# Attention inside a macaron block: the probability products in two bursts of four key tiles per unit in place of four bursts of two

## The chip, the cores and the metric

The kernel runs on one core of one Trainium2 chip. The metric is the device time of one execution in microseconds (us); lower is better. The engines are named as the profile names them: PE (matrix products), PEld (its weight loads), DVE (vector), ACT (scalar, activations), POOL (general) and SP (issues DMAs).

## The reference

The block takes x of 8 batches of 512 rows with 256 columns and adds three things one after the other. All arithmetic is in float32.

```
x = x + 0.5 * ffn(layernorm(x))      # mixture of 8 experts, the best 2 per row
x = x + attn(layernorm(x))           # 16 heads of 16 columns, 512 keys, biases
x = x + 0.5 * ffn(layernorm(x))      # the same experts again

attn:  q, k, v = split(x @ W_qkv + b_qkv)          # per head
       p = softmax(q k^T / sqrt(16))
       out = (p v) @ W_out + b_out
ffn:   h = relu(x @ W1[e]);  y = h @ W2[e];  sum of the two best experts, weighted
```

The change lies in the product p v of the attention.

## The kernel before

The program has three stages: the first mixture of experts, the attention, the second mixture. Each engine has its own instruction stream, written out by hand, and semaphores order the streams against each other. Nothing is scheduled automatically: an engine does its instructions in the order of the text and waits where the text says so. The attention takes roughly the span from 560 to 1200 us.

**Units.** The attention of batch b is cut into two units, (b, 0) and (b, 1), each with 8 of the 16 heads. There are 16 units. A unit has 32 steps s. In step s, PE makes one 128x512 tile of scores (L843) for four heads of key tile m = s // 4, ACT takes its exponential out of PSUM into `probs` (L891; the trace prints this buffer as `w2s`, whose memory it shares). Two PSUM banks take the scores in turn, so score s waits for exponential s-2 (`s_exp`, L840). `probs` is a ring of 16 tiles, so exponential s waits until the product that read tile s-16 is done (`s_pv`, L890).

**Maxima of the next unit.** The softmax subtracts a row maximum, which is found one unit ahead. Tile t of the next unit's scores is made in step s = t - 3 (L780, `maxima(s + LEAD)`; the first three before step 0). DVE reduces two tiles at a time (L941, reduction j takes tiles 2j and 2j+1), from four PSUM banks, so an even tile t waits for reduction t/2 - 2 (L820). At the unit's end PE transposes the 16 reductions (L872), ACT negates them (L909) and writes them by two DMAs into a row of the next unit's `qst` (L913). The next unit's first score waits for that row (`s_mrow`, L830).

**Probability products.** `pe_pv(m)` (L783) multiplies the four probability tiles of key tile m with `vs` (L791), four heads side by side in 17 columns each of the array, and sums four key tiles in one PSUM bank. Products 0 to 3 make the first four heads of the unit, 4 to 7 the other four. ACT copies each sum out (`heads_copy`, L884); product 4 waits for the first copy. PE transposes the copies back (`pe_heads`, L799), and DVE divides by the sums (L924, L927).

**Order of units.** One turn is: unit (b-1, 1), preparation of batch b+1 (layer norm, QKV, and SP's reload of `qst` and `kst`), projection of batch b-1, unit (b, 0). So unit (b, 0) is followed at once by unit (b, 1), while after a unit (b, 1) there is other PE work. Turns 1 to 3 and 4 to 6 are two passes of a loop (L1052). In units (b, 1) DVE also takes statistics for batch b+2 (`early`), and after them normalises its rows (L307). In units (b, 0) from b = 1 on, the engines also do the second mixture's routing of batch b-1 (`routed`): DVE normalises rows after reduction 5, PE transposes them in steps 13 and 16, makes the logits in step 20 (L342) and the ranks in step 27; DVE picks the best two experts after reductions 11 to 14. The last unit, (7, 1), has no maxima beside its scores.

Of the kernel before, what the change touches and what calls it, by code (L numbers as in the profile page):

```python
# [31 lines left out]
def macaron_kernel(nc, x_in, w_qkv, b_qkv, w_out, b_out, w_gate, w1, w2, out):  # L32
# [30 lines left out]
    with ExitStack() as ctx:  # L63
# [255 lines left out]
        def pe_norm(eng, n, b, xn, chunks=range(DC), banks=(0, 1)):  # L319
            eng.wait_ge(n.xn, TPB * b + TPB)  # L320
            for c in chunks:
                for i in range(TPB):
                    mm = nc.tensor.transpose(ps[:, banks[c], i * P:(i + 1) * P], xn[:, i, c * P:(c + 1) * P],  # L323
                                             ident[:])
                mm.then_inc(n.tp, 1)

        def act_norm(eng, n, b, bank=0):
            eng.wait_ge(n.tp, 2 * b + 1)
            nc.scalar.copy(xT[:, 0, :], ps[:, bank, :]).then_inc(n.ev0, 1)
# [26 lines left out]
        def act_route(eng, r, b):  # L356
            eng.wait_ge(r.gap, b + 1)
            nc.scalar.activation(gexp[:], gap[:], ACT.Exp).then_inc(r.exp, 1)
# [414 lines left out]
        def live_b(b, n):  # L773

            return b >= n if isinstance(b, int) else True


        def pe_max_tile(b, c, u3, s):
            pair, par, qt = s // 8, s % 2, (s % 8) // 2
            return nc.tensor.matmul(ps[:, s % 4, :], qst[:, u3, pair, qt * P:(qt + 1) * P],  # L780
                                    kst[:, u3, 2 * pair + par, :], start=True, stop=True)

        def pe_pv(eng, b, c, m):  # L783
            g, kt = m // 4, m % 4
            U8 = 8 * (2 * b + c)
            eng.wait_ge(s_exp, 4 * (U8 + m) + 4)
            if kt == 0 and (g or c or live_b(b, 1)):
                eng.wait_ge(s_oev, 2 * (2 * b + c) + g)
            for hh in range(4):
                h = c * HU + 4 * g + hh  # L790
                mm = nc.tensor.matmul(ps[32 * hh:32 * hh + VW, O_BANK, :], vs[:, vbuf(b), kt, h, :],  # L791
                                      probs[:, (4 * m + hh) % 16, :], start=(kt == 0), stop=(kt == 3))
            mm.then_inc(s_pv, 1)

        def pe_heads(eng, n, slot_):

            eng.wait_ge(s_oev, n + 1)
            for qt in range(TPB):
                mm = nc.tensor.transpose(ps[:, T_BANK, qt * P:(qt + 1) * P], osb[:, slot_, qt * P:(qt + 1) * P],  # L799
                                         ident[:])  # L800
            mm.then_inc(s_otr, 1)

        LEAD = 3
        PV_STEPS = (10, 18, 26)

        def pe_unit(eng, b, c, nxt, routed=None):


            U = None if b is None else 2 * b + c
            if nxt is not None:  # L810
                nb, ncx, nu4 = nxt
                NU = 2 * nb + ncx
                eng.wait_ge(s_ld[ncx], LOADS * nb + LOADS)

            def maxima(t):
                if nxt is None or t >= 32:
                    return
                if t % 2 == 0 and (t >= 4 or ncx or live_b(nb, 1)):

                    eng.wait_ge(s_red, 16 * NU + t // 2 - 1)  # L820
                if t == 3 and (ncx or live_b(nb, 1)):
                    eng.wait_ge(s_mev, NU)
                mm = pe_max_tile(nb, ncx, nu4, t)
                if t % 2 == 1:
                    mm.then_inc(s_mm, 1)

            for t in range(LEAD):
                maxima(t)
            if b is not None:
                eng.wait_ge(s_mrow[c], 32 * b + 32)  # L830
                if c == 0:
                    eng.wait_ge(s_vs, 2 * b + 2)
                    if not (isinstance(b, int) and b == 0):
                        eng.wait_ge(s_x2, 2 * b)
            for s in range(32):
                maxima(s + LEAD)
                if b is None:
                    continue
                if s >= 2 or c or live_b(b, 1):
                    eng.wait_ge(s_exp, 32 * U + s - 1)  # L840
                g, kt, hh = s // 16, (s % 16) // 4, s % 4
                pair, par = 2 * g + hh // 2, hh % 2
                nc.tensor.matmul(ps[:, 4 + s % 2, :], kst[:, ubuf(b, c), 2 * pair + par, kt * P:(kt + 1) * P],  # L843
                                 qst[:, ubuf(b, c), pair, :], start=True, stop=True).then_inc(s_sc, 1)
                if s in PV_STEPS:
                    pe_pv(eng, b, c, s // 4 - 2)
                    pe_pv(eng, b, c, s // 4 - 1)
                if s == 14 and c:

                    eng.wait_ge(s_at, 2 * U - 1)  # L850
                    pe_heads(eng, 2 * U - 1, 1)
                if routed is not None:

                    if s == 13:
                        eng.wait_ge(s_at, 2 * U)
                        pe_norm(eng, r1.norm, routed, xn_p, chunks=(0,), banks=(7, 7))
                    if s == 16:
                        eng.wait_ge(r1.norm.ev0, routed + 1)
                        pe_norm(eng, r1.norm, routed, xn_p, chunks=(1,), banks=(7, 7))
                    if s == 20:  # L860
                        pe_logits(eng, r1, routed)
                    if s == 27:
                        pe_ranks(eng, r1, routed)
                if s == 30:
                    if routed is not None:
                        eng.wait_ge(r1.slot, NSLOT * routed + 6)
                    if c or live_b(b, 1):
                        eng.wait_ge(s_at, 2 * U)
                    pe_heads(eng, 2 * U, 0)
            if nxt is not None:  # L870
                eng.wait_ge(s_red, 16 * NU + 16)
                nc.tensor.transpose(ps[0:32, M_BANK, 0:P], mx[:], ident[:]).then_inc(s_mtr, 1)  # L872
            if b is not None:
                for m in (6, 7):
                    pe_pv(eng, b, c, m)

        def act_unit(eng, b, c, nxt, routed=None):
            U = None if b is None else 2 * b + c

            def heads_copy(g):  # L880
                eng.wait_ge(s_pv, 8 * U + 4 * g + 4)
                if not (isinstance(U, int) and 2 * U + g < 2):
                    eng.wait_ge(s_otr, 2 * U + g - 1)
                nc.scalar.copy(osb[:, g, :], ps[:, O_BANK, :]).then_inc(s_oev, 1)  # L884

            if b is not None:
                for s in range(32):
                    eng.wait_ge(s_sc, 32 * U + s + 1)
                    if s >= 16 or c or live_b(b, 1):
                        eng.wait_ge(s_pv, 8 * U + s // 4 - 3)  # L890
                    nc.scalar.activation(probs[:, s % 16, :], ps[:, 4 + s % 2, :], ACT.Exp, scale=LOGIT_SCALE  # L891
                                         ).then_inc(s_exp, 1)
                    if s == 24:
                        heads_copy(0)
                    if routed is not None and s == 14:
                        act_norm(eng, r1.norm, routed, bank=7)
                    if routed is not None and s == 24:
                        act_route(eng, r1, routed)
            if nxt is not None:
                nb, ncx, nu4 = nxt  # L900
                NU = 2 * nb + ncx
                eng.wait_ge(s_mtr, NU + 1)
                if live_b(nb, 1) or ncx:

                    if ncx:
                        eng.wait_ge(s_mrow[0], 32 * nb + 32)
                    else:
                        eng.wait_ge(s_mrow[1], 32 * nb)
                nc.scalar.activation(mT[:], ps[0:32, M_BANK, 0:P], ACT.Copy, scale=-1.0).then_inc(s_mev, 1)  # L909
                eng.wait_ge(s_mev, NU + 1)  # L910
                for par in range(2):
                    r = 64 * par + 3 * DH
                    eng.dma_start(qst[r:r + 1, nu4, :, :].bitcast(F32), mT[16 * par:16 * par + 16, :].bitcast(F32)  # L913
                                  ).then_inc(s_mrow[ncx], 16)
            if b is not None:
                heads_copy(1)
# [110 lines left out]
        def vbuf(b):  # L1027
            return b % 3 if isinstance(b, int) else modulo[id(b)]

        def ubuf(b, c):  # L1030
            return (2 * vbuf(b) + c) % 3
# [334 lines left out]
```

## Time and profile before

| | |
|---|---|
| time before, median of 3 runs | 1571.88 us (1570.37 to 1573.79) |
| the profiled execution's own time | 1574.05 us |
| span of the profiled execution | 1572.3 us |
| PE busy, share of the span | 81% |
| DVE busy | 50% |
| ACT busy | 31% |
| mean granted PE clock | 0.945 of 2.4 GHz |

The span is the time from the first to the last instruction; 1.75 us of the profiled execution lie around it. A busy share is an average over three stages with different limits, so what the change is worth must be read from the units of the attention.

### The profile page before, as it was taken

To read this page: it belongs to the slowest core of one execution; us is meant where nothing else is said; L and a number is where in the kernel's file an instruction comes from. 1 tells how busy PE (TensorE), PEld (TensorE's weight loads), DVE (VectorE), ACT (ScalarE), POOL (GpSimd) and SP (SyncE) were. 2 spreads that over 40 slices of the span, in tenths; PEclk is the share of its full clock that TensorE was granted. 3 is DMA by queue.
4 is the path that set the end of the run, shared out by engine and by line. 5 is a ranking of instruction groups with operands and counts; after the bars stand their busy time and mean duration, and the time that the engine had idled before them with its cause. 6 is when DMAs were issued, how large, how long until landed. Compare 5 with 4: busy or idle time off the path is not lost.

```text
span 1572.3 us, 24531 instructions
## 1 busy us (share of the span) xinstructions
PE 1279.1 (81%) x5748; PEld 801.7 (51%) x5749; DVE 782.1 (50%) x2041; ACT 488.4 (31%) x929; POOL 415.9 (26%) x329
## 2 busy tenths in 40 slices
PE   3431499999994589989898989898896099999996
PEld 3431266666662244545454545454443066676664
DVE  6543133333332556677666666767652333333332
ACT  0000122222220045454545454545553022222221
POOL 3555333333332000011111020202020323333333
PEclk9999999999996589999999999999988599999998
DMA  2368344444432743434343434334101434434442
GB/s 94 128 173 264 87 68 63 66 64 64 64 54 54 120 95 55 95 96 95 96 95 98 95 83 82 90 82 97 45 28 41 144 62 64 64 64 64 65 64 37
DMA packets 104771, 132.04 MB, mean 84 GB/s; under 512 B 16304, under 2 KB 77744, under 8 KB 104624
## 3 DMA queue, kind: packets, MB, share of 16 engines
q1 hardware_dynamic: 75936, 94.34, 25.0%
q0 software_dynamic: 27456, 36.46, 14.5%
q8 instruction: 35, 0.57, 0.2%
q10 hardware_dynamic: 1296, 0.27, 0.1%
q14 instruction: 48, 0.39, 0.1%
HBM read 70.82 MB, written 63.87 MB: 86 GB/s over the span
## 4 chain that ended last, share of the span: by engine, by line
PE 53%; issue 17%; DMA 12%; DVE 9%; POOL 4%; SPq 4%; ACT 1%; DVEq 0%; ACTq 0%; POOLq 0%
PE ps L570 16%; PE ps L588 15%; DMA w2s<-in_L_ffn_W 5%; PE ps L579 4%; POOL xs_lists L440 3%; DVE mx L941 3%; PE ps L731 3%; PE ps L843 3%; DMA xs_lists<-parts,slot 2%; PE ps L561 2%; PE ps L791 2%; PE ps L780 2%; PE ps L1004 2%; DVE parts L307 1%; DMA xs_lists<-pad_rows 1%
## 5 line engine op out<-in xcount | busy, mean ns | idle before, releaser
L941 DVE TENSOR_REDUCE mx<-ps 128x2 f32<-128x1024 f32 x256 | 308.0, 1220 | 107.5 <-PE ps L780 105.5
L891 ACT ACTIVATE w2s<-ps 128x512 f32<-128x512 f32 x512 | 287.6, 598 | 224.6 <-PE ps L843 215.3
L780 PE MATMUL ps<-kst,qst 128*128 128x512 f32 x512 | 230.2, 467 | 59.4 <-DVE mx L941 22.6
L570 PE MATMUL ps<-w1s,xT 128*128 x576 | 275.4, 601 | 0.4 <-issue 0.3
L588 PE MATMUL ps<-w2s,osb 128*128 x1152 | 272.2, 379 | 0.0
L843 PE MATMUL ps<-qst,kst 128*128 128x512 f32 x512 | 227.5, 449 | 8.7 <-ACT w2s L891 7.0
L588 PEld LDWEIGHTS ps<-w2s,osb 128*128 128x128 f32 x1152 | 207.8, 190 | 22.4
L613 DVE COPY osb<-ps 128x512 f32<-128x512 f32 x144 | 99.6, 692 | 192.2 <-PE ps L579 192.2
L440 POOL DMA_INDIRECT xs_lists<-parts,slot x128 | 125.6, 981 | 242.8 <-DVE slot L433 155.4
L780 PEld LDWEIGHTS ps<-kst,qst 128*128 128x128 f32 x512 | 102.4, 205 | 157.3 <-DVE mx L941 79.4
L652 POOL DMA_INDIRECT out<-attn,tidx x72 | 111.9, 1555 | 210.5 <-DMA out<-attn,tidx 182.3
L652 POOL DMA_INDIRECT x_after_ffn<-attn,tidx x72 | 111.5, 1548 | 204.2 <-DMA x_after_ffn<-attn,tidx 173.7
L599 ACT COPY xT<-ps 128x256 f32<-128x256 f32 x144 | 53.6, 372 | 331.7 <-PE ps L561 331.6
L623 DVE TENSOR_SCALAR attn<-ps,wrow 128x256 f32<-128x256 f32 x144 | 69.6, 484 | 162.6 <-PE ps L588 162.6
L604 ACT ACTIVATE parts<-ps 128x512 f32<-128x512 f32 x144 | 86.1, 598 | 202.7 <-PE ps L570 202.7
L317 POOL TENSOR_TENSOR rstd<-veps,mhalf 128x4 f32<-128x4 f32 x24 | 24.8, 1033 | 469.5 <-DVE veps L292 469.4
L843 PEld LDWEIGHTS ps<-qst,kst 128*128 128x128 f32 x512 | 100.5, 197 | 80.2 <-ACT w2s L891 63.1
L570 PEld LDWEIGHTS ps<-w1s,xT 128*128 128x128 f32 x576 | 99.7, 193 | 71.5 <-issue 71.4
L791 PE MATMUL ps<-w2s,vs 128*17 128x512 f32 x1024 | 124.0, 602 | 0.2
L561 PE MATMUL ps<-ident,parts 128*128 128x128 f32 x288 | 56.5, 279 | 74.2 <-DMA parts<-xs_lists 74.2
L579 PEld LDWEIGHTS ps<-ident,parts 128*128 128x128 f32 x576 | 72.0, 141 | 75.1 <-issue 74.9
L323 PE MATMUL ps<-ident,parts 128*128 128x128 f32 x192 | 37.2, 347 | 82.3 <-DVE parts L307 81.6
(127 smaller groups left out, 1022.3 us busy)
## 6 DMA issues: line engine op xcount, KB each, us to landing
parts<-xs_lists SPq DMA_DIRECT2D x144, 130.0 KB, 2.1
qk_parts<-parts SPq DMA_DIRECT2D x64, 256.0 KB, 4.6
qst<-qk_parts SPq DMA_DIRECT2D x96, 128.0 KB, 4.2
kst<-qk_parts SPq DMA_DIRECT2D x96, 128.0 KB, 7.0
w2s<-in_L_ffn_W SPq DMA_DIRECT2D x16, 512.0 KB, 4.5
x<-in_L_attn_X SPq DMA_DIRECT2D x8, 512.0 KB, 3.5
w1s<-in_L_ffn_W SPq DMA_DIRECT2D x8, 512.0 KB, 4.0
x<-x_after_ffn SPq DMA_DIRECT2D x8, 512.0 KB, 3.8
```

The source lines that it names most:

```text
L440: nc.gpsimd.indirect_dma_start(out=xs_dram[:, :], out_offset=bass.IndirectOffsetOnAxis(ap=slot[:, i, k:k + 1], axis=0), in_=xn[:, i, :], i ...
L561: mm = nc.tensor.transpose(ps[:, u % 2, c * P:(c + 1) * P], xs[:, u, c * P:(c + 1) * P], ident[:])
L570: mm = nc.tensor.matmul(ps[:, 2 + w, :], xsT[:, w, c * P:(c + 1) * P], w1s[:, ds(e, 1), c:c + 1, :].rearrange("p a b f -> p (a b f)"), sta ...
L579: mm = nc.tensor.transpose(ps[:, 4 + w, c * P:(c + 1) * P], hid[:, w, c * P:(c + 1) * P], ident[:])
L588: mm = nc.tensor.matmul(ps[:, 6 + w, 0:D], hidT[:, w, c * P:(c + 1) * P], w2s[:, ds(e, 1), c:c + 1, :].rearrange("p a b f -> p (a b f)"), ...
L613: nc.vector.tensor_copy(hidT[:, w, :], ps[:, 4 + w, :]).then_inc(q.hT, 1)
L652: nc.gpsimd.indirect_dma_start(out=total[:, :], out_offset=bass.IndirectOffsetOnAxis(ap=tidx[:, j:j + 1], axis=0), in_=ysb[:, j % 4, :], i ...
L780: return nc.tensor.matmul(ps[:, s % 4, :], qst[:, u3, pair, qt * P:(qt + 1) * P], kst[:, u3, 2 * pair + par, :], start=True, stop=True)
L791: mm = nc.tensor.matmul(ps[32 * hh:32 * hh + VW, O_BANK, :], vs[:, vbuf(b), kt, h, :], probs[:, (4 * m + hh) % 16, :], start=(kt == 0), st ...
L843: nc.tensor.matmul(ps[:, 4 + s % 2, :], kst[:, ubuf(b, c), 2 * pair + par, kt * P:(kt + 1) * P], qst[:, ubuf(b, c), pair, :], start=True, ...
L891: nc.scalar.activation(probs[:, s % 16, :], ps[:, 4 + s % 2, :], ACT.Exp, scale=LOGIT_SCALE).then_inc(s_exp, 1)
L941: nc.vector.tensor_reduce(dst, ps[:, bk:bk + 2, :].unsqueeze(2), AXX, ALU.max).then_inc(s_red, 1)
```

## The change

Before, a unit's eight products come in four bursts of two: in steps 10, 18 and 26, and at the end of the unit behind the transposition of the maxima. After, they come in two bursts of four: products 0 to 3 in step 17, and 4 to 7 at the end. ACT's copy of the first sum moves from behind exponential 24 to behind exponential 18.

```
-        PV_STEPS = (10, 18, 26)
+        PV_STEP = 17
...
-                if s in PV_STEPS:
-                    pe_pv(eng, b, c, s // 4 - 2)
-                    pe_pv(eng, b, c, s // 4 - 1)
+                if s == PV_STEP:
+                    for m in range(4):
+                        pe_pv(eng, b, c, m)
...
             if b is not None:
-                for m in (6, 7):
+                for m in range(4, 8):
                     pe_pv(eng, b, c, m)
...
-                    if s == 24:
+                    if s == PV_STEP + 1:
                         heads_copy(0)
```

On PE, in a routed unit (b, 0), this stood around step 18 before; L780 is a tile of maxima, L843 a score, L791 the four matmuls of a product, L786 its wait for the exponentials, L342 the logits of step 20:

```order
L780 MATMUL ps<-kst,qst 128x512
L840 REGISTER_ALU
L843 MATMUL ps<-qst,kst 128x512
L786 ISA
L791 MATMUL ps<-w2s,vs 17x512 x4
L786 ISA
L791 MATMUL ps<-w2s,vs 17x512 x4
L820 REGISTER_ALU
L780 MATMUL ps<-kst,qst 128x512
L840 REGISTER_ALU
L843 MATMUL ps<-qst,kst 128x512
```

And this stands there now, from the score of step 17 to the score of step 18:

```order
L843 MATMUL ps<-qst,kst 128x512
L786 ISA
L791 MATMUL ps<-w2s,vs 17x512 x4
L786 ISA
L791 MATMUL ps<-w2s,vs 17x512 x4
L786 ISA
L791 MATMUL ps<-w2s,vs 17x512 x4
L786 ISA
L791 MATMUL ps<-w2s,vs 17x512 x4
L780 MATMUL ps<-kst,qst 128x512
L840 REGISTER_ALU
L843 MATMUL ps<-qst,kst 128x512
```

The burst now stands one step earlier and is twice as long; tile 21 of the maxima, the second of reduction 10, comes behind it and no longer ahead of it.

At the end of the same unit PE has, behind the transposition of the maxima (L872) and ahead of the next unit's first tiles (L780), these rows more:

```order
 L872 MATMUL ps<-ident,mx 32x128
+L786 ISA
+L791 MATMUL ps<-w2s,vs 17x512 x4
+L786 ISA
+L791 MATMUL ps<-w2s,vs 17x512 x4
 L786 ISA
 L791 MATMUL ps<-w2s,vs 17x512 x4
```

The two products come behind the transposition, and so do not delay it.

## Rows read from the trace of the kernel before

**Rows 1.** Groups by line, 640 to 1250 us: count, then busy us and mean ns
```profile
L891 ACT ACTIVATE w2s<-ps 128x512 f32<-128x512 f32 x448 | 252.1, 598 | 202.3 <-PE ps L843 194.7
L941 DVE TENSOR_REDUCE mx<-ps 128x2 f32<-128x1024 f32 x208 | 250.7, 1220 | 79.6 <-PE ps L780 77.7 <-DVE x L1014 1.4
```
**Rows 2.** Waits of PE, 560 to 1200 us: total us, times, longest us
```profile
PE ps L780 <- DMA qst<-mT: 19.5, 6, 3.7
...
PE ps L780 <- issue: 4.9, 2, 4.0
PE ps L323 <- DVE parts L307: 3.3, 6, 0.6
```
**Rows 3.** Timeline of ACT, unit (3, 1): start, us, operation, idle before and releaser
```profile
866.88 3.59 ACT L891 ACTIVATE w2s<-ps 128x512 f32<-128x512 f32 x6 [1.90 <-PE ps L843]
...
873.60 2.97 ACT L891 ACTIVATE w2s<-ps 128x512 f32<-128x512 f32 x5 [1.67 <-PE ps L843]
```
**Rows 4.** Timeline of PE, unit (3, 1) and the preparation behind it
```profile
864.27 1.91 PE L791 MATMUL ps<-w2s,vs 128*17 128x512 f32 x16
866.11 0.50 PE L780 MATMUL ps<-kst,qst 128*128 128x512 f32 x1
...
871.00 1.91 PE L791 MATMUL ps<-w2s,vs 128*17 128x512 f32 x16
...
878.45 1.09 PE L323 MATMUL ps<-ident,parts 128*128 128x128 f32 x8 [0.56 <-DVE parts L307]
```
**Rows 5.** Timeline of PE, unit (4, 0), a routed one
```profile
904.49 1.91 PE L791 MATMUL ps<-w2s,vs 128*17 128x512 f32 x16
...
907.76 0.50 PE L780 MATMUL ps<-kst,qst 128*128 128x512 f32 x1 [0.24 <-DVE mx L941]
...
912.07 1.91 PE L791 MATMUL ps<-w2s,vs 128*17 128x512 f32 x16
...
914.95 1.85 PE L342 MATMUL ps<-wg,xT 128*128 128x8 f32 x16
```
**Rows 6.** Timeline of DVE, unit (4, 0)
```profile
905.19 1.38 DVE L307 TENSOR_SCALAR parts<-x,rstd,nmr 128x256 f32<-128x256 f32 x4
...
914.91 1.23 DVE L941 TENSOR_REDUCE mx<-ps 128x2 f32<-128x1024 f32 x1 [1.62 <-PE ps L780]
916.83 0.19 DVE L368 COPY lg<-ps 128x32 f32<-128x32 f32 x1 [0.70 <-PE ps L342]
```
**Rows 7.** Timeline of PE, unit (4, 0) to (4, 1)
```profile
925.91 0.28 PE L872 MATMUL ps<-ident,mx 128*32 128x128 f32 x1
...
932.06 0.79 PE L780 MATMUL ps<-kst,qst 128*128 128x512 f32 x1 [3.13 <-DMA qst<-mT]
...
940.47 1.91 PE L791 MATMUL ps<-w2s,vs 128*17 128x512 f32 x16
```
**Rows 8.** Timeline of PE, start of unit (6, 1)
```profile
1098.16 0.80 PE L780 MATMUL ps<-kst,qst 128*128 128x512 f32 x1 [3.21 <-DMA qst<-mT]
...
1105.77 1.91 PE L791 MATMUL ps<-w2s,vs 128*17 128x512 f32 x16
```
**Rows 9.** Timeline of PE, the last unit (7, 1)
```profile
1168.06 0.73 PE L843 MATMUL ps<-qst,kst 128*128 128x512 f32 x2 [1.51 <-DMA qst<-mT]
...
1175.59 3.62 PE L791 MATMUL ps<-w2s,vs 128*17 128x512 f32 x16
...
1195.02 1.91 PE L791 MATMUL ps<-w2s,vs 128*17 128x512 f32 x16
```
**Rows 10.** Stretches: us, busy PE, PEld, DVE, ACT, POOL (count), PEclk, DMA share, GB/s
```profile
916.83:925.90 9.07, 8.10 (x43) 4.32 (x42) 8.34 (x36) 6.07 (x12) 0.37 (x1) 1.00 0.00 1
930.80:937.50 6.70, 5.44 (x13) 4.03 (x14) 3.65 (x3) 2.99 (x5) 0.96 (x1) 0.50 1.01 259
1124.00:1132.00 8.00, 5.45 (x38) 3.11 (x37) 1.98 (x5) 2.01 (x5) 0.00 (x0) 1.00 0.02 4
1169.75:1180.00 10.25, 10.25 (x26) 3.27 (x26) 0.00 (x0) 5.41 (x10) 3.22 (x4) 0.50 0.15 52
```

## The prediction

> **What bounds the kernel now.** PE is busiest, but not the limit at every step. The groups by line come first: an exponential costs ACT 0.60 us, a reduction of two tiles of maxima costs DVE 1.22 us, so both need 0.60 us per step [rows 1]. PE makes two tiles per step, and between bursts its step also takes 0.60: eight steps fill the 4.89 us from 866.11 to 871.00 [rows 4], which is ACT's pace. In a burst the roles change. Two products hold PE for 1.84 us (864.27 to 866.11) [rows 4], and ACT, with only two score banks ahead of it, idles 1.90 [rows 3]: a burst of two is paid almost in full, on either engine.
>
> The list of PE's waits comes next, for the places outside the steps. The longest is the row of negated maxima, written by DMA at the end of unit (b, 0): six waits, 19.5 us, at most 3.7; one of 4.0 at the loop's branch after unit (3, 0) belongs beside them [rows 2], and one of 1.51 at the last unit [rows 9]. The preparation waits six times for DVE's normalised rows, 3.3 us in all [rows 2], so 0.55 each, as at 878.45 [rows 4].
>
> Third, the clock. After the wait of 3.13 us at 932.06 [rows 7] the granted clock is 0.50, the lower level of 1.2 GHz, from 930.8 to 937.5 [rows 10]. Such a start has 11 steps before its first burst, 8.41 us here (932.06 to 940.47) [rows 7] and 7.61 after unit (6, 0) [rows 8], these being the longest and the shortest of six. At the pace of rows 4 they would take 4.89 + 3 x 0.60 = 6.7.
>
> **The routed units (b, 0), b = 1 to 7.** Here DVE sets the time, and the bursts are partly free. The burst at 904.49 [rows 5] lies beside DVE's rows (905.19, 1.38 us [rows 6]) and the reduction behind them; tile 16 still waits 0.24 for DVE at 907.76 [rows 5]. Without this burst tile 16 comes no earlier: gain 0. From 916.83 to 925.90 DVE is busy 8.34 of 9.07 us [rows 10], in many short operations that wait on each other; the burst of step 26 lies in that stretch, so taking it out gains 0 too. Only the middle burst (912.07) is on the path, and it doubles.
>
> The long burst takes twice 1.84 less one change into and out of the product's form. A burst of 16 records lasts 1.91 at full clock [rows 4] and 3.62 at half [rows 9]; with a fixed part f and a part w that doubles, w = 1.71 and f = 0.20. I take 3.58 for the long burst, 1.74 more than now, f being perhaps half exposed. It starts one step of 0.47 earlier than the burst at 912.07, at 911.60, and ends at 915.18. Then come three steps to the logits, where before there were two in 1.04 (912.07 + 1.84 to 914.95 [rows 5]); the third adds 0.6, as exponential 18 must end first. Logits at 916.8 in place of 914.95: 1.9 late. DVE can't use the hole: tile 21 of reduction 10 now lies behind the burst, so it idles there, with 10 and 11 done after it, in place of the idle of 1.62 and 0.70 of now [rows 6]. The chain from 916.83 on moves by 1.9, and with it the transposition of the maxima (925.91) and their DMA, which lands 6.15 after it [rows 7]. The two more products at the end lie inside these 6.15: the transposition's 0.2, the burst's 3.58 and three tiles' 1.0 make 4.8. So each routed unit passes on 1.9: for b = 1, 2, 4, 5, 6 **+9.5**. For b = 3 the branch restarts PE, 4.0 after its burst [rows 2]; whether that counts from the burst or from the last wait before it no row tells, so it is 1.9 to 3.6, taken at **+2.8**. For b = 7 the wait was 1.51 [rows 9], and 1.74 more products overrun it by 0.2: **+2.1**.
>
> **Unit (0, 0)** has no routing; ACT sets its steps. ACT's idle at bursts was 1.90 + 1.90 + 1.67 = 5.5 (the copy of the first sum covers part of the third) [rows 3]; now it is 1.90 + 1.74 = 3.6. The copy itself still stands on ACT's path, at step 18. Transposition and landing come earlier: **-1.8**.
>
> **Units (b, 1).** The same -1.8 in the steps, but behind them the preparation starts only after the end burst, 1.74 longer: 0. DVE has six reductions left after the burst, 7.3 us, against ACT's 12 exponentials and a copy, 7.8 [rows 1], so it doesn't become the limit. But the normalised rows are counted from the last reduction, not from the burst: the wait of 0.55 goes, six times, **-3.3**.
>
> **The clock at the starts of (b, 1).** The wait of 3.1 to 3.7 shrinks by 1.74 to 1.4 to 2.0, and PE has work to its beginning. I expect the clock to stay at 2.4 GHz: in the 8 us from 1124 PE was busy only 5.45, in waits of under 1 us, and kept 1.00 [rows 10]. Against it stands the last unit, low from 1169.75 to 1180 after a wait of 1.51, but with half the PE work behind it [rows 9, 10]. Each start gains 8.0 - 6.7 = 1.3, six times: **-7.8**, at worst 0. (The start behind the branch keeps its wait.)
>
> **The last unit** has scores only. From first score to the end of the last burst it takes 1195.02 + 1.84 - 1168.06 = 28.8 [rows 9]. Afterwards, at full clock: 0.8 to the first exponential, 16 of them 9.6, half a step 0.5, burst 3.6, 0.45 to the next exponential, 12 and a copy 7.7, score 31 0.4, burst 3.6: 26.6, **-2.2**. If its clock falls as now, the first 11 scores give 7.5 us (1168.06 to 1175.59), 0.68 each; 18 take 12.3, a long burst at half clock 7.0, the rest 12.1: +2.6 instead.
>
> **The clock inside the routed units.** Where the burst at step 10 was, PE now waits: of 904.5 to 907.8 only two steps, 1.2 us, are work. That hole is like the one of the last unit (1.51 and then sparse scores), whose clock fell [rows 9, 10], so it may fall here, depending on how the two meet. A fall costs 1.3, as at the starts; between 0 and 7 x 1.3 = 9.1. I take two of seven, **+2.6**.
>
> The Trainium skill, page "TensorE: Matmul & The Clock Gate", section "A second HAM failure mode: psum-queue depth-cycling", says that short idle spells between groups of matmuls, from cycling through PSUM banks, can make the clock go back and forth. That speaks against this change, whose tiles of maxima cycle through four banks. Rows 10 show both outcomes, a low and a full stretch after short waits; by the rule all seven units would fall, and the sum be 6.5 higher.
>
> **Sum:** 9.5 + 2.8 + 2.1 - 1.8 - 3.3 - 7.8 - 2.2 + 2.6 = +1.9 on the span of 1572.3, so 1574.2, with 1.75 around it 1575.9. That execution was 2.2 above the median, so the forecast is **1573.8**: not to be told from before, a measurement of this kernel telling no less than 0.2% (3.1 us).
>
> **Rivals.**
> - *The clock falls in the holes* (0.25). In all seven routed units: +6.5, so 1580.3; in the last unit alone +4.8, 1578.6. For it: the hole has as little work as the one before the low stretch at 1169.75. Against it: the stretch at 1124.
> - *The starts stay slow* (0.15). If waits of 1.4 to 2.0 lower the clock as those of 3.1 do, the -7.8 is lost: 1581.6. For it the last unit's wait of 1.51; against it PE's full work on both sides. It decides from one start in two upward.
> - *The change of form is on the path* (0.15), faster. 32 bursts fewer save 32 x 0.20 = 6.4 if PE, not ACT or DVE, were the limit around each: 1567.4. For it: eight steps take 4.89 and start with three of PE's own pace. Against it: ACT's idle (1.90) is longer than the burst, so it is ACT's chain that restarts. It decides once more than half of the bursts end on PE. The Trainium skill, page "TensorEngine Tiling (Array Packing)", section "Key Properties", says that a change of tiling mode drains the array, without a price; by this rule the change would be a gain in every unit.
>
> **Chances.** Forecast 0.45, within 0.2%. Slower by more 0.40 (0.25 + 0.15), faster 0.15. The range takes in the faster rival at one end and the slower ones, single or partly together, at the other: 1567 to 1583.
>
> **What would show it.** Right: the logits of a routed unit 1.9 later after its first tile; the wait at 932.06 shrunk to about 1.4; the clock at 1.00 in the starts of (b, 1); no wait on L307 in the preparation; the last unit at 26.6. Wrong: a routed unit no longer than before (DVE not the limit), a DMA that lands later than 6.15 after the transposition (SP's reload of the stacks starts with score 31, which now comes earlier against it), or low clock in a routed unit's first half.

## The result, and the profile of the changed kernel

| | before | changed |
|---|---|---|
| median of 8 runs, us | 1571.71 (1569.32 to 1574.98) | 1578.86 (1575.65 to 1581.48) |
| ratio | | 1.0044, 95% interval 1.003 to 1.0057 |
| the profiled execution: own time, span, us | 1574.05, 1572.3 | 1577.15, 1575.4 |

The change makes the kernel slower by 0.44%, some 7 us. That lies inside the range (1567 to 1583), but it is not the likeliest case, which was no change (1573.8).

To see where the 7 us come in, the attention is cut at the transpositions of the maxima (L872), of which there is one at the end of each unit that has a next one. From the transposition of unit (b, 0) to that of (b, 1) lie the wait for the row and the unit (b, 1); from there to that of (b + 1, 0) lie the end burst, the preparation, the projection and a routed unit. The differences of after against before, each from one profile, are:

| stretch | us |
|---|---|
| first score to the transposition of (0, 0) | -1.6 |
| row wait and unit (b, 1), b = 0 to 6 | -2.4, -2.1, -3.9, +0.8, -1.5, -3.9, -0.5: -13.4 |
| end burst, preparation, routed unit (b, 0), b = 1 to 7 | +3.1, +4.1, +3.1, +3.1, +3.1, +3.1, +3.6: +23.1 |
| transposition of (7, 0) to the output projection (L1004) of batch 7 | -0.6 |
| sum | +7.5 |

The rest of this one execution was 4.4 us shorter than before, in code that the change doesn't touch, so its span grew by 3.1 only; the sum of the attention, 7.5, agrees with the medians (7.15), more closely than one execution can be counted on to do (the other versions below show by how much).

The routed unit comes first: PE in unit (4, 0), start, us, operation, and in brackets the idle before it with its releaser (against [rows 5]). The first line is the tile from which the times are counted; in the kernel before it is this one:

```profile
897.53 0.50 PE L780 MATMUL ps<-kst,qst 128*128 128x512 f32 x1 [0.69 <-DVE mx L941]
```

In the changed kernel:

```profile
897.70 0.50 PE L780 MATMUL ps<-kst,qst 128*128 128x512 f32 x1 [0.69 <-DVE mx L941]
...
907.94 0.50 PE L780 MATMUL ps<-kst,qst 128*128 128x512 f32 x1 [1.58 <-DVE mx L941]
...
911.79 3.63 PE L791 MATMUL ps<-w2s,vs 128*17 128x512 f32 x32
915.35 0.50 PE L780 MATMUL ps<-kst,qst 128*128 128x512 f32 x1
...
917.11 1.84 PE L342 MATMUL ps<-wg,xT 128*128 128x8 f32 x16
...
928.08 0.28 PE L872 MATMUL ps<-ident,mx 128*32 128x128 f32 x1 [0.69 <-DVE mx L941]
```

The wait of 0.24 for DVE at tile 16 has become 1.58, and the tile comes 10.24 after the first line (907.94), before 10.23 (907.76): the burst of step 10 was free, and where it stood PE now idles; such an idle spell with sparse work around it is called a hole here. The long burst takes 3.56 us (911.79 to 915.35), 1.72 more than the 1.84 of the short one. From the same line the logits come 1.99 later and the transposition 2.00 later. DVE in the same unit (against [rows 6]):

```profile
905.36 1.38 DVE L307 TENSOR_SCALAR parts<-x,rstd,nmr 128x256 f32<-128x256 f32 x4
...
915.89 2.36 DVE L941 TENSOR_REDUCE mx<-ps 128x2 f32<-128x1024 f32 x2 [3.56 <-PE ps L780]
919.00 0.19 DVE L368 COPY lg<-ps 128x32 f32<-128x32 f32 x1 [0.75 <-PE ps L342]
```

DVE, which sets this unit's time, idles for the whole burst (3.56 in place of 1.62) and then does two reductions in a row.

ACT in unit (3, 1) (against [rows 3]):

```profile
863.70 1.09 ACT L891 ACTIVATE w2s<-ps 128x512 f32<-128x512 f32 x2 [1.61 <-PE ps L791]
866.90 0.60 ACT L891 ACTIVATE w2s<-ps 128x512 f32<-128x512 f32 x1 [2.11 <-PE ps L843]
```

Two of the long idle spells remain of three, 3.72 us in place of 5.48. The first is new: sixteen tiles of exponentials are held, so exponential 16 can only be written when product 0 has read its tile, and that product now comes behind score 17.

PE's waits, 560 to 1206 us: total, times, longest (against [rows 2]):

```profile
PE ps L780 <- DVE mx L941: 33.7, 65, 1.6
PE ps L780 <- DMA qst<-mT: 8.2, 5, 2.5
...
PE ps L780 <- issue: 4.6, 2, 3.6
```

The waits for the row fell from 19.5 to 8.2, and the preparation's wait on L307 is gone. The start of a unit (b, 1) reaches from the wait for its row to its first burst. PE at the starts of units (4, 1) and (5, 1) (against [rows 7]):

```profile
935.01 0.50 PE L780 MATMUL ps<-kst,qst 128*128 128x512 f32 x1 [2.20 <-DMA qst<-mT]
...
947.17 3.63 PE L791 MATMUL ps<-w2s,vs 128*17 128x512 f32 x32
```
```profile
1018.21 0.50 PE L780 MATMUL ps<-kst,qst 128*128 128x512 f32 x1 [0.62 <-DMA qst<-mT]
```

And stretches: us, then busy PE, PEld, DVE, ACT, POOL (count), PEclk, DMA share, GB/s (against [rows 10]):

```profile
936.25:939.75 3.50, 3.46 (x9) 2.49 (x8) 2.78 (x3) 2.49 (x5) 0.00 (x0) 0.51 1.07 217
...
738.25:741.75 3.50, 3.50 (x12) 2.71 (x11) 1.96 (x2) 1.80 (x4) 0.00 (x0) 0.51 0.00 0
```
```profile
1018.25:1029.50 11.25, 11.13 (x40) 6.25 (x40) 11.05 (x12) 8.86 (x16) 3.21 (x4) 1.00 0.79 219
680.25:683.75 3.50, 3.50 (x9) 2.62 (x9) 2.45 (x2) 1.90 (x4) 2.21 (x3) 0.51 1.05 243
847.50:854.25 6.75, 6.05 (x13) 4.20 (x14) 3.75 (x4) 2.38 (x4) 2.10 (x3) 0.50 1.05 264
```

This is where the forecast broke. Of the six starts without a branch three ran at 2.4 GHz (the clock held), after waits of 1.08, none and 0.62 (units (0, 1), (2, 1), (5, 1)); the other three still fell to 1.2 GHz, after 1.79, 2.20 and 2.53 (at 680.25, 936.25 and 1103.5). The start behind the loop's branch is low too (847.50), and so is one routed unit's hole (738.25, unit (2, 0)).

The last unit (against [rows 9]): PE, and its low stretch.

```profile
1174.18 0.73 PE L843 MATMUL ps<-qst,kst 128*128 128x512 f32 x2
...
1186.63 3.63 PE L791 MATMUL ps<-w2s,vs 128*17 128x512 f32 x32
...
1198.71 3.63 PE L791 MATMUL ps<-w2s,vs 128*17 128x512 f32 x32
```
```profile
1178.50:1185.50 7.00, 6.51 (x14) 3.33 (x14) 0.33 (x2) 5.11 (x9) 1.12 (x2) 0.51 0.10 38
```

The wait of 1.51 is gone, but the clock fell again, later, in the sparse scores ahead of the burst. From first score to the end of the last burst it takes 1198.71 + 3.56 - 1174.18 = 28.1, against 28.8 before and 26.6 forecast.

### The profile page after: what moved, and what is told of

Its sections match the earlier page's. It is cut to its first block, busy times and chain, and to the rows that moved or that the text cites. A ratio compares the mean times of both kernels' runs of the same rounds, so it can differ in the third digit from the quotient of the medians.

```text
span 1575.4 us, 24543 instructions
## 1 busy us (share of the span) xinstructions
PE 1279.7 (81%) x5748; PEld 800.7 (51%) x5749; DVE 780.6 (50%) x2041; ACT 490.0 (31%) x929; POOL 416.4 (26%) x329
## 4 chain that ended last, share of the span: by engine, by line
PE 65%; DMA 11%; DVE 9%; issue 7%; SPq 4%; ACT 2%; POOL 2%; ACTq 0%; DVEq 0%; POOLq 0%
PE ps L570 16%; PE ps L588 15%; PE ps L843 7%; PE ps L791 6%; PE ps L780 5%; DMA w2s<-in_L_ffn_W 5%; PE ps L579 4%; DVE mx L941 4%; PE ps L731 4%; PE ps L561 2%; PE ps L1004 2%; DMA qst<-mT 2%; PE ps L739 2%; DMA xs_lists<-pad_rows 1%; POOL xs_lists L440 1%
## 5 line engine op out<-in xcount | busy, mean ns | idle before, releaser
L780 PE MATMUL ps<-kst,qst 128*128 128x512 f32 x512 | 227.6, 463 | 62.5 <-DVE mx L941 37.8
L843 PE MATMUL ps<-qst,kst 128*128 128x512 f32 x512 | 228.7, 451 | 9.3 <-ACT w2s L891 6.6
L780 PEld LDWEIGHTS ps<-kst,qst 128*128 128x128 f32 x512 | 100.9, 202 | 143.3 <-DVE mx L941 82.7
L843 PEld LDWEIGHTS ps<-qst,kst 128*128 128x128 f32 x512 | 99.2, 194 | 86.1 <-ACT w2s L891 72.5
L791 PE MATMUL ps<-w2s,vs 128*17 128x512 f32 x1024 | 116.1, 594 | 0.0
```

## The experiments

All times are medians of five rounds beside the kernel before, which took 1572.07 us beside e1 to e4, 1570.78 beside e5 to e8 and 1571.15 beside e9 to e11. "Profile" is the sum over the stretches of the table above, against before. "Full" is the time from score 0 of a unit (b, 1) to its first burst at 2.4 GHz throughout. One profile is one execution: its sum lies up to 3.4 us off the difference of the medians, in e5 5.2. Edits are shown against the changed kernel, those of e5 and e9 against the kernel before.

**e1 and e2: the change in one kind of unit alone.** e1 keeps the four bursts in the routed units; e2 makes two bursts in the routed units alone.

```
+        FOUR = {10: (0, 1), 18: (2, 3), 26: (4, 5), "end": (6, 7), "copy": 24}
+        TWO = {17: range(4), "end": range(4, 8), "copy": 18}
+        def plan(routed):
+            return TWO if routed is None else FOUR     # e2: FOUR if routed is None else TWO
...
-                if s == PV_STEP:
-                    for m in range(4):
-                        pe_pv(eng, b, c, m)
+                for m in plan(routed).get(s, ()):
+                    pe_pv(eng, b, c, m)
```

> The seven routed units keep four bursts of two; the other nine units have two bursts of four. Theory 1, the loss lies in the routed units alone (2.0 us each, 14.8 in all) and the rest of the change is a gain: unit (0,0) -1.6, six units (b,1) with their preparation about -0.7 each, the last unit -0.5, so some 6 us under before: about 1566 us. Rival, a long burst costs about the same in every unit (7.2 us over 16 units, 0.45 each): nine units lose 4 us, about 1576 us.

> The complement: only the seven routed units have two bursts of four, the other nine keep four bursts of two. Theory 1: 14.8 us lost in the routed units, some 4 given back by the shorter wait and the higher clock at the start of the units behind them, so about 11 over before: 1582 us. Rival of an equal loss in every unit: 3 over before, 1575 us.

e1: 1570.45, ratio 0.9981 (0.9969 to 0.9994); profile -2.0. e2: 1585.79, ratio 1.0084 (1.0063 to 1.0106); profile +12.4. So all of the loss is made in the routed units, as forecast. The profiles nearly add up: the rows before (b, 1)'s transpositions give -10.3 and -3.8, after -13.4; those before the routed ones +8.3 and +16.2, after +23.1, where e2 has two falls of the clock in holes and after has one, each 1.1 to 1.3. The last stretch doesn't add up: +1.6 and 0.0, after -0.6. The routed units alone are 23.1 - 8.3 = 14.8 in after: seven times 1.97 and one fall of 1.07. e1's +8.3 is the end burst of (b, 1), 1.72 longer, less the wait of 0.55 that vanishes, which would be 1.17: measured are 1.10 in each of six, and 1.66 in the seventh, which has no preparation.

But e1 gained less than expected (1566). It keeps the long waits at the starts, since (b, 0) has its short end burst, so its clock gains nothing, and its last unit lost 1.6 in place of gaining 2.2. PE in e1 at the start of (4, 1):

```profile
930.19 0.80 PE L780 MATMUL ps<-kst,qst 128*128 128x512 f32 x1 [3.55 <-DMA qst<-mT]
```

In e2 the waits were 1.63, 2.18 and 2.44 at (1, 1), (4, 1) and (6, 1). At the first start the clock fell, and at the other two it did not (7.41, 6.54 and 6.26 from score 0 to burst). So the length of the wait by itself does not decide, in the range of 1.6 to 2.5 us.

**e3: the split pair mended.** The second tile of reduction 10 is put ahead of the burst.

```
                 if s == PV_STEP:
+                    maxima(s + LEAD + 1)
                     for m in range(4):
...
-                maxima(s + LEAD)
+                if b is None or s != PV_STEP + 1:
+                    maxima(s + LEAD)
```

> The changed kernel, but tile 21 of the maxima is made ahead of the burst in step 17, so that DVE can do reduction 10 beside the burst. Theory P, the burst's length ahead of the logits of step 20 moves the chain: the logits come at the same time and so does all behind them; as the change, about 1579 us. Rival D, the split pair leaves DVE a reduction (1.2 us) behind in each of the seven routed units: about 8 us under the change, 1571 us.

1582.31, ratio 1.0059 (1.0038 to 1.0081); profile +7.4: no gain. DVE in unit (4, 0):

```profile
911.82 1.22 DVE L943 TENSOR_REDUCE mx<-ps 128x2 f32<-128x1024 f32 x1
916.39 1.23 DVE L943 TENSOR_REDUCE mx<-ps 128x2 f32<-128x1024 f32 x1 [3.36 <-PE ps L780]
918.55 0.19 DVE L368 COPY lg<-ps 128x32 f32<-128x32 f32 x1 [0.94 <-PE ps L342]
```

Reduction 10 now lies beside the burst, and DVE idles 3.36 behind it all the same: the logits, on PE behind the burst, are what the chain waits for, and the routed stretches are +3.05 to +3.09 as in after (but for two falls of the clock in holes, at (2, 0) and (7, 0)). The split pair costs nothing. The starts of e3 are those of the change, but in its profile five of six held: (1, 1) fell after a wait of 1.79, and (4, 1) and (6, 1) held after 1.74 and 1.86.

**e4: the bursts of steps 10 and 18 as before.** In routed units products 0 and 1 in step 10, 2 and 3 in step 18, four at the end; the rest as in the change.

```
+        MIX = {10: (0, 1), 18: (2, 3), "end": range(4, 8), "copy": 24}
+        def plan(routed):
+            return TWO if routed is None else MIX
```

> Routed units: two products in step 10 (beside DVE's rows), two in step 18, four at the end (inside the wait for the row of maxima); the others as in the change. Theory 1: the steps of the routed units as before, the gains of the other units (6 us) kept, and the shorter wait gives back clock at the starts of the units behind (0.6 each, 4 in all): 1561 to 1564 us. Rival, the longer end burst delays the next unit's start by its 1.74 us, or the burst of step 26 was needed as cover: seven times up to 1.74 on top of 1566, up to 1578 us.

1567.91, ratio 0.9964 (0.995 to 0.9979); profile -2.6. PE in its unit (4, 0):

```profile
892.89 0.50 PE L780 MATMUL ps<-kst,qst 128*128 128x512 f32 x1 [0.69 <-DVE mx L944]
...
903.13 0.50 PE L780 MATMUL ps<-kst,qst 128*128 128x512 f32 x1 [0.24 <-DVE mx L944]
...
907.45 1.91 PE L791 MATMUL ps<-w2s,vs 128*17 128x512 f32 x16
...
910.31 1.85 PE L342 MATMUL ps<-wg,xT 128*128 128x8 f32 x16
...
921.28 0.28 PE L875 MATMUL ps<-ident,mx 128*32 128x128 f32 x1 [0.69 <-DVE mx L944]
```

Its transposition comes 28.39 after the first line, before 28.38, and the long end burst behind it lies in the row's wait. So the burst in step 26 was worth nothing on the path. That in step 10 stands in e4 as before; that it was free too is shown by tile 16 of the changed kernel (10.24 against 10.23). What is left as the loss is the doubling of the middle burst, as the prediction had it. The routed stretches are +1.1 each, as in e1. That e4 is slower than expected is again the starts and the last unit: the starts of (1, 1) and (2, 1) kept 2.4 GHz after waits of 2.00 and 1.76 (10.97 from score 0 to the burst), the clock at those of (4, 1), (5, 1) and (6, 1) fell after 2.29, 3.07 and 2.33 (11.65 to 11.86), the one behind the branch took 12.57, and the last stretch is +1.2.

**e5 and e9: the clock alone.** The kernel before, with 12 unread matmuls on PE behind the three first tiles of each unit (b, 1), so that PE works through the wait for the row; their bank is overwritten by score 0. They are extra work and change no output. e5 has them at every start, e9 not behind the branch and not in (0, 1), the first unit of the loop's first pass.

```
             for t in range(LEAD):
                 maxima(t)
+            if c == 1 and nxt is not None and b is not None:  # e9: ... and (vbuf(b) or isinstance(b, int))
+                for t in range(12):
+                    pe_max_tile(nb, ncx, nu4, t, bank=4)
```

> The kernel before, with 12 more matmuls (about 2.8 us at full clock, results overwritten unread) in PE's wait for the row of maxima at the starts of units (b,1), b = 0 to 6; nothing else changed. Theory clock: the starts run at full clock, 11 steps to the first burst in 6.5 us in place of 7.0 to 7.8 from the first score, six starts about 1 us each, 6 us under before: 1566 us. Rival, the first steps are slow for another reason (DMA traffic of the reload, late reductions): no change, 1572 us.

> The kernel before with the 12 unread matmuls in the starts of units (1,1), (2,1), (4,1), (5,1) and (6,1) only, not in the two that come first in a pass of the loop, where they stood behind the branch and added 2.8 us. Theory clock: five starts at full clock, 1.0 us each, 5 us under before: 1566 us. Rival, the total does not follow these starts (what they gain is lost at a later wait): 1571 us.

e5: 1571.15, ratio 0.9993 (0.998 to 1.0006), its runs in two groups near 1566 and 1572; profile, one of the lower group, -4.9. e9: 1567.46, ratio 0.9972 (0.996 to 0.9984), 4.4 us by the ratio and 3.7 by the medians; profile -2.0. PE at the start of (4, 1), in e5, then e9:

```profile
926.50 3.70 PE L780 MATMUL ps<-kst,qst 128*128 128x512 f32 x15
931.10 0.50 PE L780 MATMUL ps<-kst,qst 128*128 128x512 f32 x1 [0.90 <-DMA qst<-mT]
...
937.94 1.91 PE L791 MATMUL ps<-w2s,vs 128*17 128x512 f32 x16
```
```profile
925.84 3.74 PE L780 MATMUL ps<-kst,qst 128*128 128x512 f32 x15
930.26 0.50 PE L780 MATMUL ps<-kst,qst 128*128 128x512 f32 x1 [0.69 <-DMA qst<-mT]
...
937.10 1.91 PE L791 MATMUL ps<-w2s,vs 128*17 128x512 f32 x16
```

With PE busy in the wait the 11 steps take 6.50 us (931.43, score 0, to 937.94), where before they took 7.01 to 7.82, 7.43 on average: the clock costs 0.93 us a start. Behind the branch the unread matmuls run ahead of the real ones and delay score 0, which comes 11.36 after the transposition in place of 7.93:

```profile
844.10 5.53 PE L780 MATMUL ps<-kst,qst 128*128 128x512 f32 x16 [3.86 <-issue]
```

That stretch is 2.8 longer than before. It explains a part of e5's missing gain; why its runs fall in two groups stays open. In e9 five starts at 0.93 would give 4.6, and the runs show 3.7 to 4.4. In its profile four run at full clock (6.24 to 6.51) and at one the clock fell, after a row that came late (a wait of 1.87 behind the unread matmuls). The five stretches are 0.8 shorter in sum and no more: the start of (4, 1) gained 1.3 in its 11 steps, but later in the unit DVE waited for the rows of its early statistics, PE waited for DVE, and the clock fell from 949.40 to 952.81, so that this stretch is +1.7. DVE and PE there:

```profile
947.13 0.43 DVE L283 BATCH_NORM_STATS2 stats<-x 128x6 f32<-128x256 f32 x1 [3.02 <-DMA x<-x_after_ffn]
...
948.74 0.50 PE L780 MATMUL ps<-kst,qst 128*128 128x512 f32 x1 [1.79 <-DVE mx L944]
```

So a gain at a start can be lost at a later wait, as the rival of e9 had it, in this execution at one start of five.

**e6, e7, e8: with the last unit in four bursts.** e7 is e4 with the last unit in four bursts; e6 adds 4 unread matmuls at the starts of (b, 1); e8 is e1 with four bursts in the last unit and 12 unread matmuls.

```
+        def plan(routed, nxt):                        # e6, e7
+            return MIX if routed is not None else FOUR if nxt is None else TWO
```

> As the run with routed bursts in 10, 18 and at the end, but the last unit keeps four bursts of two. Theory: the last unit in two bursts loses about 1.2 us because its long stretch of scores alone runs at the low clock: 1566.7 us. Rival, a long burst costs nothing there: 1568 us.

> As the run with routed bursts in 10, 18 and at the end (1567.9), but the last unit keeps four bursts of two, and 4 more matmuls (0.9 us, unread) fill part of the wait at the starts of units (b,1). Theory clock: about 1.2 us from the last unit and 2 to 3 us from starts that no longer fall to 1.2 GHz: 1564 us. Rival: the fillers delay starts whose row has landed already: 1567 us or more.

> As the run with four bursts in the routed units (1570.5), but the last unit keeps four bursts too, and 12 more matmuls (2.8 us, unread) fill the wait of 3.3 to 4.2 us at the starts of units (b,1). Theory clock: six starts run at full clock, 17 steps to the first burst in 11.0 us in place of 11.7 to 12.4, 5 to 6 us, and the last unit gives 1.5: 1563 to 1564 us. Rival, clock is not what slows the starts: 1569 us.

e7: 1563.02, ratio 0.9952 (0.9936 to 0.9968); profile -8.5. e6: 1562.94, 0.9949 (0.9935 to 0.9964); -8.3. e8: 1566.73, 0.9969 (0.9958 to 0.9979); -1.3. Four unread matmuls, also behind the branch, brought nothing that can be measured. In e8 the starts run at full clock but for one (10.94 to 10.98, and 11.49 after a wait of 2.12 behind the unread matmuls), but the stretch with the branch is +2.3 and the last one +1.5. In e7, without unread matmuls, the clock fell after waits of 1.97, 1.77 and 2.47 and held after one of 1.87.

**e10: the best of both.** e7 with 6 unread matmuls in the starts of e9.

> As the run with routed bursts in 10, 18 and at the end and four bursts in the last unit (1563.0), with 6 unread matmuls (1.4 us) in the same five starts. Theory clock: about half of the five starts no longer fall, 0.9 us each, less what the fillers delay where the row lands early: 1 to 2 us under, 1561 to 1562 us. Rival: 1563 us or more.

1559.98, ratio 0.9932 (0.9915 to 0.9949); profile -12.2: 11 us faster than before, the lowest median of all. PE's waits, 555 to 1190 us:

```profile
PE ps L780 <- issue: 4.0, 2, 3.0
...
PE ps L780 <- DMA qst<-mT: 2.1, 3, 1.0
```

The six starts without a branch take 10.97, 10.98, 10.96, 10.95, 10.95 and 10.73 from score 0 to their burst, where after took 10.97 to 11.12 in three and 11.75 to 11.87 in three. That is the "full" value. Against e7 the gain, 0.2%, is smaller than the two intervals.

**e11: the changed kernel with the last unit in four bursts.**

```
+        def plan(routed, nxt):
+            return FOUR if nxt is None else TWO
```

> The changed kernel, but the last unit keeps four bursts of two. Theory: the last unit's long burst and its 18 scores at the low clock cost 1.5 to 2.5 us against four bursts: 1576.5 to 1577.5 us. Rival, as the prediction has it, two bursts are 2.2 us better there: 1581 us.

1576.05, ratio 1.0035 (1.0022 to 1.0049), which overlaps the interval of the change: not told apart; profile +8.3. In its profile the last stretch is +1.1, as with two bursts in e1, e3 and e4 (+1.2 to +1.6) and unlike after's (-0.6). With four bursts it is -1.1 to -1.8 in e5, e6, e7, e9 and e10, but 0.0 in e2 and +1.5 in e8. It hangs on where the clock falls in that sparse unit, in both forms.

Up to the last unit e11 is the changed kernel, but here too five starts of six held, (1, 1) after a wait of 1.71 and (4, 1) after this one:

```profile
932.51 0.50 PE L780 MATMUL ps<-kst,qst 128*128 128x512 f32 x1 [1.88 <-DMA qst<-mT]
```

(6, 1) fell after 2.83, and in two routed units ((4, 0), (5, 0)) the clock fell in the hole.

## Why the prediction was right in its range and wrong in its forecast

Its terms against what the stretches show (scores and landings read at each start):

| term | predicted | measured |
|---|---|---|
| routed units, with their clock falls (+13.3 + 2.6) | +15.9 | +14.8 |
| units (b, 1): steps, end burst, preparation | -3.3 | -2.7 |
| unit (0, 0) | -1.8 | -1.6 |
| **the clock at the starts of (b, 1)** | **-7.8** | **-1.9** |
| landing of the row and the branch | +0.9 | -0.5 |
| last unit, with its 0.2 | -2.0 | -0.6 |
| sum | +1.9 | +7.5 |

**Routed units: right, in mechanism and size.** 1.97 each against 1.9; the long burst 3.56 against 3.58; DVE idle through it; the burst in step 10 free, shown by tile 16, and that in step 26, shown by e4; the end burst hidden in the row's wait. One hole of seven lost the clock, at 1.07, and two of seven in e2, e3 and e11, at 1.1 to 1.3, where two at 1.3 were allowed for. The Trainium skill, page "TensorE: Matmul & The Clock Gate", section "A second HAM failure mode: psum-queue depth-cycling", tells of a kernel whose clock goes back and forth with short idle spells between groups of matmuls, without a share; taken as a rule for every hole, as the prediction's rival took it, it would have had all seven fall, and that did not come.

**Units (b, 1) and (0, 0): right.** A unit's steps gain 1.57 (unit (0, 0), and (b, 1) in e1 on average, 10.3 us plus 0.7 of later landings, over seven) against 1.8. Over the seven, 11.0 of gain stands against the 8.3 of end burst and preparation, so -2.7. That it is less than the 1.76 of ACT's idle may lie in the new wait for product 0; no run tried it.

**The step that failed is "The clock at the starts of (b, 1)".** It expected every wait to shrink below what lowers the clock, and 1.3 back at each of six starts. Three starts of six kept the clock, and gave about 0.8 each; three fell again and gave 0.5 together; and the start behind the branch, on which nothing had been counted, lost 1.0. (Each is the time from score 0 to the unit's transposition, after less before, plus the 1.57 of the steps: 0.68, 0.82 and 0.86; 0.38, 0.44 and a loss of 0.30; a loss of 0.97.) The size was a little large as well: from the first tile to the burst the six starts of before take 7.95 on average and e5's start of (4, 1) 6.84 (931.10 to 937.94), so 1.1, of which 0.93 lie behind score 0; the rest of it stands under the landing here. This one step holds 5.9 us of a miss of 5.6; the others cancel. In e10 all six starts held, and by the same measure they give 5.75 in place of 7.8: so some 2.0 of the 5.9 are size, 2.9 the starts that fell, and 1.0 the branch. How many fall differs from one execution to the next: e3 and e11, with the starts of the change, held at five of six and have -3.6 and -3.5 in this row, but more falls in holes (two each) and a longer last stretch (+1.4 and +1.1). So the step failed in all three profiles, by 4 to 6 us. e5, e9 and e10 show the mechanism on which the step rests: with PE busy in the wait, the starts run at 2.4 GHz, but for one of five in e9. No run filled the waits of the changed kernel itself.

**The rival "the starts stay slow"** gave 1581.6 and came half true, and so did the time, 1578.9. **"The clock falls in the holes"** came in one unit of seven. That its other form, the last unit alone, gave 1578.6, next to the measured time, is chance: that unit was 0.6 shorter and not 2.6 longer. **"The change of form is on the path"** didn't come: the routed stretches grow by the middle burst, and what the others gain, 1.57 a unit, is less than ACT's idle at the bursts explains by itself. The Trainium skill, page "TensorEngine Tiling (Array Packing)", section "Key Properties", says that a change of tiling mode drains the array; by that alone fewer bursts would have been a gain in every unit, but e2, with two bursts fewer in each routed unit, is slower in each.

**The landing** (6.15 from the transposition to the waiting tile, held fixed) was not fixed: score 0 came 5.20 to 7.60 after the transposition, before 6.26 to 7.18. The six waits of before were not 3.1 to 3.7 either: the first was 2.65. Over the six starts the landing gave 1.9 back, and the branch took 1.4 (7.47 from transposition to restart, before 6.08), between the 0 and the 1.7 that the prediction left open. Why the row lands sooner or later stays open, and so does why one wait of 2.2 lowers the clock and another doesn't. A fixed effect of the place is excluded: (1, 1) and (4, 1) fell in after and held in e11, which is the same kernel up to the last unit.

## What to carry to other kernels

A burst that lies beside another engine's work is free, and one on the path is not: before merging bursts, find for each which it is, and move only products into waits that exist (the end burst in the row's wait, e4 and e7), never onto the one that is paid (step 17). A clock that a shorter wait is to keep is a gain for a share of the starts only (here it held behind nine of 19 waits of 1.6 to 2.6); fill the wait with PE work, where it is not at a branch, and it holds more often (at four of five starts in e9, at all five in e10).

## What the hardware showed unexpectedly

- In the changed kernel, e2, e3, e4, e7 and e11 there are 19 waits of 1.6 to 2.6 us ahead of a start. The granted clock was 1.2 GHz behind ten of them (1.63 to 2.53) and stayed at 2.4 GHz behind nine (1.71 to 2.44). It fell behind three more of this length that came after unread matmuls (1.87 to 2.30 in e9, e8 and e6). In all runs it stayed behind the waits of up to 1.2 ahead of a start with maxima, and fell behind those of 2.65 to 4.28.
- Twelve unread matmuls (15 tiles take 3.70) in a wait of 3 us or so mostly kept the clock (six starts of six in e5, four of five in e9, five of six in e8): 6.50 us for 11 steps in place of 7.43, and 3.7 (medians) to 4.4 us (ratio) over the five starts of e9.
- The loop's branch leaves PE idle for 3.0 to 4.3 us behind the last work ahead of it. With short end bursts PE restarted 5.83 to 6.40 us after the transposition (five profiles), with the long ones, 1.72 longer, 6.86 to 7.47 (eight profiles), so a part of the burst hides in it.
